# A graph layer on one core: columns copied in pairs on VectorE, and some rows fetched one by one by SP

## The chip, the cores and the metric

The kernel runs on one core of a Trainium2 chip. The metric is device time in microseconds; less is better. The core has five engines with a queue of their own: PE (matmuls), DVE (VectorE), ACT (ScalarE), POOL (GpSimd) and SP (SyncE, here only transfers). They run beside each other and are tied by semaphores alone.

## The reference

A message-passing layer over 12500 nodes and 212500 edges, 128 features, edges sorted by `dst`:

```python
x[src], edge_attr                                   # 212500 rows of 128 each
msg      = relu(concat(x[src], edge_attr) @ W_msg + b_msg)
summed   = segment_sum(msg, dst); counts = segment_sum(1, dst)
mean_msg = summed / max(counts, 1)
h        = concat(x, mean_msg) @ W_upd + b_upd
h        = layernorm(h) * gamma + beta
h        = relu(h + x)
out      = layernorm(x + h)                          # 12500 x 128, float32
```

## The kernel before

**First part.** y = x @ W_msg[0:128] + b_msg is made for all nodes in 25 pieces of 512 and stored to DRAM as `y_rows`. x transposed stays in SBUF (`x_all`, the first half of `acc`). The second half of `acc` holds smaller tiles, among them `turned_x` and `column_at`.

**Blocks.** The edges are cut into 104 blocks of 16 tiles of 128 edges; a block is 4 groups of 4 tiles. For a group, PE makes the products of the edges with W_msg[128:256] (`edge_products`, L665), DVE adds the fetched rows of y (`run_block`, L1103, the "add"), ACT takes the relu (L493), and two groups later PE sums the messages by matmul with a one-hot matrix into PSUM (`sum_group`, L690, and the counts, L694). PSUM has three banks for the products, so the products of a group wait for the add three groups earlier.

**How x[src] comes in.** For 14 of a block's 16 tiles POOL gathers 128 rows of `y_rows` each by one indirect DMA (L566). Its wait ahead of a group's gathers is that the add of two blocks earlier has read the buffer. For the last two tiles of a block the 256 columns of x transposed are copied side by side into `turned_x` (a buffer for even and one for odd blocks), during the block before; PE multiplies them by W_msg[0:128] (L667) and in place of rows the bias stands in the buffer. ACT copies 144 of the 256 columns (L464), DVE 112 (L1063), each as four bytes at an address that a register holds. The registers are filled from a list, 12 to 20 at a time (L331, TENSOR_LOAD). A column list of 1 KB a block comes from DRAM by SP (L373). These copies begin with block 6; blocks 0 to 2 are gathered from x itself and turned by PE, blocks 3 to 5 gather all 16 tiles.

**Order on DVE and ACT.** Both take the copies in pieces between their other work: per group a piece of 16 columns, the add, a piece of 12 on DVE; 20, the relu, 16 on ACT.

**Updates.** Every block finishes one tile of 120 nodes: ACT copies the sums out of PSUM (L473), DVE adds the overflow of the tile before (L1067), zeroes the bank (L940) and makes the two layer norms in three parts (`second`, `third`, `fourth`: L986 to L1031); PE multiplies by W_upd (L703 to L705). x transposed for it is fetched again (`xT_buf`), x as rows too (`x_buf`). The last three tiles are updated together after the last block.

**Order on SP.** `fetch(b)` waits for the products of block b - 2, then asks for the edges of block b (1 MB), the column list, the store of an update and the node rows of the next (L378, L373, L344, L340, L341).

Of the kernel before, what the change touches and what calls it, by code (L numbers as in the profile page):

```python
# [23 lines left out]

# [5 lines left out]
P = 128  # L30
TILES = 16
GROUP = 4
# [10 lines left out]
LISTED = 6  # L43
EPS = 1e-5
# [10 lines left out]
DVE_PARTS = tuple(sum(map(len, DVE_CHUNKS[half])) for half in range(2))  # L55
ACT_PARTS = tuple(sum(map(len, ACT_CHUNKS[half])) for half in range(2))
COUNTED = 32
SUM_LAG = 2
# [27 lines left out]
def graph_layer(nc, xT, x_rows, edgesT, src_tiles, dst_tiles, dst_rows, w_msg, b_msg, w_upd, b_upd, gamma, beta,  # L86
# [5 lines left out]
    assert F == P and 0 < REST and REST * F <= 512 and COLS >= 4 * STAGED  # L92
# [4 lines left out]
    assert 2 * SEG <= BANK and 2 * F + 1 <= BANK - WINDOW and MOST_TILES * P <= BANK - WINDOW  # L97
    assert NB % 2 == 0 and LISTED % 2 == 0 and LISTED >= 6 and ZRING <= PRODUCTS
# [6 lines left out]
    columns_dram = nc.dram_tensor("columns_of_blocks", [NB, COLUMNS], I32).ap()  # L105

    with ExitStack() as ctx:
# [25 lines left out]
        ones = sb("ones", [P, P], BF16)  # L133
        least = sb("least", [P, GROUPS])
# [14 lines left out]
        xT_buf = sb("xT_buf", [P, 2, NT])  # L149
# [12 lines left out]
        ident = sb("ident", [P, P])  # L162
        wide_dst = sb("wide_dst", [P, TILES])
# [13 lines left out]
        column_f = carve(MOST_TILES * NB).rearrange("p (a n) -> p a n", a=MOST_TILES)  # L177
        column_i = carve(COLUMNS).bitcast(I32)
# [3 lines left out]
        seg_sums = carve(2 * 2 * SEG).rearrange("p (h a n) -> p h a n", h=2, a=2)  # L182
        seg_last = carve(REST * 2 * SEG).rearrange("p (t a n) -> p t a n", t=REST, a=2)
# [46 lines left out]
        last_copied = sem("last_copied")  # L230
        roll_done = sem("roll_done")
        places_in = sem("places_in")
        numbers_made = sem("numbers_made")
        column_f_made = sem("column_f_made")
        columns_turned = sem("columns_turned")
# [5 lines left out]
        bias_rows = sem("bias_rows")  # L241
        rolled = sem("rolled")
# [42 lines left out]
        CONSTS = 7  # L285
# [20 lines left out]

        def tiles_gathered(b, s):

            tiles = tiles_with_edges(GROUPS * b + s)
            return min(tiles, GROUP - COLUMN_TILES[b % 2]) if b >= LISTED and s == GROUPS - 1 else tiles  # L310

        def has_columns(b):
            return LISTED <= b <= LAST_COLUMNS

        def column_blocks(b):
            return (b - LISTED) // 2 + 1

        def products_of(bank):
# [28 lines left out]
        def _(sp):  # L347
# [27 lines left out]
            def fetch(b):  # L375
# [13 lines left out]
                if b >= 3:  # L389
                    load_node(b - 3)  # L390
# [882 lines left out]
```

## Time and profile before

| | us |
|---|---|
| median of 3 runs | 1874.76 (1871.6 to 1884.77) |
| the profiled execution | 1873.18 |
| its span in the profile | 1871.3 |
| ACT busy | 1674.7 (89%) |
| DVE busy | 1620.7 (87%) |
| PE busy | 1586.8 (85%) |
| POOL busy | 1393.2 (74%) |

Register, semaphore and DMA-issuing instructions do not count as busy, so the idle time of an engine may still be its own work: the profile then puts it down to "issue". A wait that has another engine's line behind the arrow is a real one.

### The profile page before, as it was taken

The numbers are of one execution on the slowest core, as the hardware profiler recorded it, in microseconds if no ns is written. First come the engines' busy times: TensorE is split into PE (matmuls) and PEld (weight loads), VectorE is DVE, ScalarE is ACT, GpSimd is POOL, SyncE is SP. The second block draws the span as 40 slices with busy tenths as digits, with TensorE's granted clock in tenths as the row PEclk, the third lists the DMA queues.
The fourth block names the chain that finished last, engine by engine and source line by source line (L and its number), as shares of the span: only waits on it lengthen the run. The fifth ranks groups of instructions, "written<-read, shape, count | busy, mean of one in ns | idle before, by whom it ended". The sixth has DMA issues, their size and how long they took to land.

```text
span 1871.3 us, 53888 instructions
## 1 busy us (share of the span) xinstructions
PE 1586.8 (85%) x9686; PEld 1491.0 (80%) x9686; DVE 1620.7 (87%) x13212; ACT 1674.7 (89%) x14707; POOL 1393.2 (74%) x1478
## 2 busy tenths in 40 slices
PE   5988988988888988889888888898888888888886
PEld 5887877878787878878787878787887878787875
DVE  4489999988988898898888988988898889988986
ACT  0269999999999999999999999999999999999993
POOL 7777777777777777777777777777777777777773
PEclk8987577576767576675667576767666676767676
DMA  9744344344344344443444343443443443443442
GB/s 289 258 156 133 111 130 133 111 131 132 111 130 134 109 132 120 121 133 116 125 133 121 120 133 111 130 133 111 130 130 112 130 133 109 132 123 119 132 125 55
DMA packets 124543, 244.83 MB, mean 131 GB/s; under 512 B 44504, under 2 KB 83730, under 8 KB 110786
## 3 DMA queue, kind: packets, MB, share of 16 engines
q1 hardware_dynamic: 75337, 141.69, 22.8%
q0 software_dynamic: 46944, 96.24, 18.9%
q10 hardware_dynamic: 1921, 3.43, 0.6%
q14 instruction: 259, 2.12, 0.4%
q8 instruction: 82, 1.34, 0.3%
HBM read 228.12 MB, written 13.12 MB: 129 GB/s over the span
## 4 chain that ended last, share of the span: by engine, by line
ACT 78%; PE 7%; DVE 5%; issue 4%; ACTq 4%; DMA 1%; DVEq 0%; SPq 0%
ACT acc L464 64%; ACT msg L493 10%; ACTq L331 4%; ACT acc L473 2%; DVE acc L1063 2%; PE banks L665 2%; PE banks L690 2%; ACT stdev L454 2%; PE banks L641 1%; DMA acc<-xT 1%; PE banks L667 1%; DVE msg L1103 1%; DVEq L331 0%; PE banks L694 0%; PE banks L652 0%
## 5 line engine op out<-in xcount | busy, mean ns | idle before, releaser
L566 POOL DMA_INDIRECT rows<-y_rows,src_idx x1371 | 1299.5, 948 | 417.8 <-issue 417.8
L464 ACT ACTIVATE acc<-acc 128x4 uint8 x13968 | 1407.8, 190 | 48.2 <-issue 38.7
L1063 DVE COPY acc<-acc 128x4 uint8 x10864 | 878.0, 198 | 42.5 <-issue 36.7
L690 PE MATMUL banks<-acc,msg 128*128 128x48 f32 x3328 | 628.6, 350 | 246.9 <-ACT msg L493 219.2
L690 PEld LDWEIGHTS banks<-acc,msg 128*128 128x128 f32 x3328 | 609.4, 274 | 285.5 <-issue 284.3
L665 PE MATMUL banks<-wm,edge_buf 128*128 128x128 f32 x3328 | 704.9, 368 | 1.0 <-DVE acc L1133 1.0
L665 PEld LDWEIGHTS banks<-wm,edge_buf 128*128 128x128 f32 x3328 | 599.1, 264 | 17.6 <-issue 1.2
L493 ACT ACTIVATE msg<-msg 128x512 f32<-128x512 f32 x416 | 255.8, 615 | 57.7 <-DVE msg L897 33.4
L1103 DVE TENSOR_TENSOR msg<-banks,rows 128x512 f32<-128x512 f32 x404 | 274.6, 680 | 8.7 <-PE banks L665 6.2
L694 PE MATMUL banks<-acc,ones 128*32 128x48 bf16 x1664 | 130.0, 204 | 0.0
L667 PE MATMUL banks<-wm,acc 128*128 128x128 f32 x388 | 106.2, 370 | 0.0
L694 PEld LDWEIGHTS banks<-acc,ones 128*32 128x32 bf16 x1664 | 77.7, 104 | 30.6
L933 DVE TENSOR_TENSOR acc<-banks,dst_rel 128x768 f32<-128x768 f32 x104 | 98.8, 950 | 0.1
L667 PEld LDWEIGHTS banks<-wm,acc 128*128 128x128 f32 x388 | 90.5, 287 | 0.0
L703 PE MATMUL banks<-wu,xT_buf 128*120 128x128 f32 x204 | 78.3, 486 | 0.0
L454 ACT ACTIVATE stdev<-moments,eps 120x1 f32<-120x1 f32 (+1 forms) x206 | 58.5, 284 | 14.6 <-DVE moments L971 14.5
L473 ACT ACTIVATE acc<-banks 128x336 f32<-128x336 f32 x102 | 46.0, 451 | 24.0 <-issue 23.3
L966 DVE BATCH_NORM_STATS2 stats<-hid 120x6 f32<-120x128 f32 x204 | 60.1, 294 | 7.1 <-DVE hid L1016 0.2
L704 PE MATMUL banks<-wu,acc 128*120 128x128 f32 x210 | 65.3, 414 | 0.0
L986 DVE TENSOR_TENSOR xbeta<-x_buf,beta_b 120x128 f32<-120x128 f32 x102 | 30.5, 299 | 37.7 <-issue 37.0
L977 DVE RECIPROCAL rstd<-stdev 120x1 f32<-120x1 f32 (+1 forms) x206 | 32.1, 156 | 33.5 <-issue 29.3
L566 POOL DMA_INDIRECT rows<-y_rows,first_idx x48 | 46.2, 962 | 17.5 <-issue 17.2
(91 smaller groups left out, 755.9 us busy)
## 6 DMA issues: line engine op xcount, KB each, us to landing
edge_buf<-edgesT SPq DMA_DIRECT2D x104, 1024.0 KB
rows<-y_rows,src_idx POOLq DMA_INDIRECT x1371
acc<-xT SPq DMA_DIRECT2D x25, 256.0 KB, 5.5
y_rows<-acc SPq DMA_DIRECT2D x25, 256.0 KB, 5.3
xT_buf<-xT SPq DMA_DIRECT2D x102, 60.0 KB
x_buf<-x_rows SPq DMA_DIRECT2D x102, 60.0 KB
out<-out_buf SPq DMA_DIRECT2D x102, 60.0 KB
acc<-columns_of_blocks SPq DMA_DIRECT2D x97, 1.0 KB
```

The costliest lines, as they stand in the source:

```text
L454: act.activation(stdev[0:NT, which, 0:tiles], moments[0:NT, which, 0:tiles, 1], ACT.Sqrt, bias=eps[0:NT, :])\
L464: ins = act.activation(x_bytes[:, 4 * to:4 * to + 4], x_bytes[:, bass.ds(value - COLUMN_BASE, 4)], ACT.Copy)
L473: act.activation(seg_sums[:, t % 2, :, :].rearrange("p a n -> p (a n)"), banks[:, seg_bank(t), 0:2 * SEG], ACT.Copy).then_inc(seg_copied, 1)
L493: act.activation(msg[:, s, :], msg[:, s, :], ACT.Relu).then_inc(relu_done, 1)
L566: pool.indirect_dma_start(into[:, j * F:(j + 1) * F], None, table, bass.IndirectOffsetOnAxis(ap=indices[:, tile:tile + 1].bitcast(U32), ax ...
L665: last = pe.matmul(z, edges[:, tile * P:(tile + 1) * P], wm[:, 1, :], start=True, stop=x_cols is None)
L667: last = pe.matmul(z, x_cols, wm[:, 0, :], start=False, stop=True)
L690: pe.matmul(seg_places[:, bass.ds(place, WINDOW)], msg[:, s, j * F:(j + 1) * F], onehot[:, half, GROUP * s + j, :], start=False, stop=(j = ...
L694: last = pe.matmul(seg_places[0:COUNTED, bass.ds(place + SEG, WINDOW)], ones[:, 0:COUNTED], onehot[:, half, GROUP * s + j, :].bitcast(BF16 ...
L933: dve.tensor_tensor(onehot[:, b % 2, :, :], numbers.unsqueeze(1).to_broadcast([P, TILES, WINDOW]), dst_rel[:, b, :, :].rearrange("p g j -> ...
L1063: ins = dve.tensor_copy(x_bytes[:, 4 * to:4 * to + 4], x_bytes[:, bass.ds(value - COLUMN_BASE, 4)])
L1103: dve.tensor_tensor(msg[:, s, :], zp[:, group % ZRING, :], rows[:, slot, :], ALU.add)\
```

## The change

1. **Pairs.** DVE makes two columns of `turned_x` with one instruction: `(first_of_pair AND one) XOR other` on a tile that holds -1 and 0. Element 0 becomes `one XOR other`, element 1 `other`. At the start of the next block one XOR over 72 pairs takes the second out of the first. DVE now makes 144 columns of a block (pieces of 16 and 20) and ACT 112 (12 and 16).
2. **Single rows.** In every fifth block from 11 on (19 blocks) one tile less is gathered by POOL; its 128 rows are fetched by SP, one transfer each, 18 and 8 in every block, into buffers of their own (`rows_mixed`).
3. **Columns from block 3 on**, from a short list made early; POOL gathers 14 tiles for blocks 3 to 5. Blocks 1, 2 and 4 hold the copies for 3, 4 and 5.
4. A PSUM bank is cleared by a PE matmul with zeros (L796) in place of a DVE memset; x transposed for the update is read from `x_all` in place of `xT_buf`.
5. **The end.** The last tiles without edges are left out, the updates of block 103 are made in its groups 0 and 1, and the products of the last three tiles that need no sums are made ahead.

```diff
-DVE_CHUNKS = (((16, 12),) * 4,) * 2
-ACT_CHUNKS = (((20, 16),) * 4,) * 2
+DVE_CHUNKS = (((16, 20), (16, 20), (16, 20), (16, 20)),) * 2
+ACT_CHUNKS = (((12, 16), (12, 16), (12, 16), (12, 16)),) * 2
+ROW_FIRST = 11
+ROW_EVERY = 5
+ROWS_EDGES, ROWS_STORE = 18, 8
...
+            tiles = tiles_with_edges(GROUPS * b + s)
+            if s == GROUPS - 1 and has_columns(b):
+                tiles = min(tiles, GROUP - COLUMN_TILES[b % 2] - (b in row_blocks))
...
+            return {1: FIRST_COLUMNS, 2: FIRST_COLUMNS + 1, 3: None}.get(b, b + 1 if has_columns(b + 1) else None)
...
+                    for r in range(0, P, ROWS_LOADED):
+                        values = register_values(mybir.EngineType.SP, row_list[0:1, k % 2, r:r + ROWS_LOADED], 0, n_nodes - 1)
+                        for e, value in enumerate(values):
+                            into = rows_mixed[r + e:r + e + 1, k % 2, (GROUP - MOST_TILES - 1) * F:(GROUP - MOST_TILES) * F]
+                            sp.dma_start(into, y_dram[bass.ds(value, 1), :]).then_inc(tile_rows_in[k], 16)
+                            yield
...
                 sp.wait_ge(z_ready, GROUPS * (b - 2) + GROUPS)
                 sp.dma_start(edge_buf[:, b % 2, :], edgesT[b, :, :]).then_inc(edges_in[b % 2], 16)
+                if b >= FIRST_ROWS:
+                    some_rows(ROWS_EDGES)
...
+                if b >= FIRST_ROWS:
+                    some_rows(ROWS_STORE)
...
+            act.wait_ge(early_lists_made, 1)
+            act.dma_start(columns_dram[FIRST_COLUMNS:LISTED, :].rearrange("b (t n) -> (b t) n", n=P), early_i[0:LISTED_EARLY, :])\
+               .then_inc(early_lists_out, 16)
+            act.wait_ge(early_lists_out, 16)
...
             def copy_columns(slot, at, values):
-                for e, value in enumerate(values):
-                    to = COLS + slot * COLUMNS + at + e
-                    ins = dve.tensor_copy(x_bytes[:, 4 * to:4 * to + 4], x_bytes[:, bass.ds(value - COLUMN_BASE, 4)])
-                ins.then_inc(dve_columns[slot], 1)
+                for e in range(0, len(values), 2):
+                    one, other = (x_bytes[:, bass.ds(values[e + k] - COLUMN_BASE, 4)].bitcast(I32) for k in range(2))
+                    ins = dve.tensor_scalar(turned_bits[:, slot, at + e:at + e + 2], first_of_pair[:, :], one, other,
+                                            ALU.bitwise_and, ALU.bitwise_xor)
+                ins.then_inc(pairs_made, 1)
+
+            def part_pairs(b):
+                first, past = FIRST_COLUMN[b % 2], ACT_FIRST[b % 2]
+                dve.wait_ge(pairs_made, PAIR_PARTS * (b - FIRST_COLUMNS + 1))
+                dve.tensor_tensor(turned_bits[:, b % 2, first:past:2], turned_bits[:, b % 2, first:past:2],
+                                  turned_bits[:, b % 2, first + 1:past:2], ALU.bitwise_xor).then_inc(dve_columns[b % 2], 1)
...
-                        if b <= NB - SEGMENTS + LAG:
-                            zero_segments(seg_bank(b - LAG) - 4, seg_bank(b - LAG) - 3)
...
+            def clear_segment(t):
+                pe.wait_ge(seg_copied, t + 1)
+                pe.matmul(banks[:, seg_bank(t), 0:2 * SEG], nothing[:, 0:P], nothing[:, 0:2 * SEG], start=True, stop=True,
+                          skip_group_check=True)
...
+                    if b == NB - 1:
+                        if s == 0:
+                            third(b - LAG - 2)
+                            second(b - LAG - 1)
+                            roll(b - LAG)
+                            fourth(b - LAG - 2)
+                        if s == 1:
+                            third(b - LAG - 1)
+                            second(b - LAG)
+                            fourth(b - LAG - 1)
+                        continue
```

DVE, the seam between two blocks, before (L1103 is the add, L331 fills registers, L1063 copies columns):

```order
L1103 TENSOR_TENSOR msg<-banks,rows 128x512
L331 TENSOR_LOAD acc
L1063 COPY acc<-acc 128x4 x12
L1067 TENSOR_TENSOR acc<-acc 128x2x48
L940 MEMSET banks 128x336
L977 RECIPROCAL rstd<-stdev 120x1
L1031 TENSOR_SCALAR out_buf<-hid,moments,rstd 120x128
```

DVE, the same seam in the change (L1181 are the pairs: ISA are register instructions, L1189 is the XOR that parts them, L370 fills registers):

```order
L1181 ISA x2
L1181 TENSOR_SCALAR acc<-first_of_pair,acc 128x2
L1193 TENSOR_TENSOR acc<-acc 128x2x48
L1089 RECIPROCAL rstd<-stdev 120x1
L1146 TENSOR_SCALAR out_buf<-hid,moments,rstd 120x128
L1045 TENSOR_TENSOR acc<-banks,dst_rel 128x768
L1189 TENSOR_TENSOR acc<-acc 128x72
L370 TENSOR_LOAD acc
```

The memset is gone, the XOR stands ahead of the block's first piece, and every pair has two register instructions ahead of it where a copy had none.

SP, one block before, from the edges to the next edges:

```order
L378 DMA edge_buf<-edgesT 128x2048
L373 DMA acc<-columns_of_blocks 1x256
L344 DMA out<-out_buf 120x128
L340 DMA xT_buf<-xT 128x120
L341 DMA x_buf<-x_rows 120x128
```

SP in the change, from the last single rows of one block over its node rows to the next edges and rows (of the 26 single rows of a block three stand here; L429 are the single rows and the register instruction ahead of each):

```order
L429 ISA
L429 DMA acc<-y_rows 1x128
L378 DMA x_buf<-x_rows 120x128
L441 DMA edge_buf<-edgesT 128x2048
L429 ISA
L429 DMA acc<-y_rows 1x128
L429 ISA
L429 DMA acc<-y_rows 1x128
```

SP has the single rows between transfers that others wait for: 18 ahead of the column list and the store, 8 ahead of the node rows.

## Rows read from the trace of the kernel before

**Rows 1.** The page: busy time by engine, and the chain by engine.

```profile
PE 1586.8 (85%) x9686; PEld 1491.0 (80%) x9686; DVE 1620.7 (87%) x13212; ACT 1674.7 (89%) x14707; POOL 1393.2 (74%) x1478
...
ACT 78%; PE 7%; DVE 5%; issue 4%; ACTq 4%; DMA 1%; DVEq 0%; SPq 0%
```

**Rows 2.** Busy time by stretch: us, PE, PEld, DVE, ACT, POOL, clock, DMA, GB/s.

```profile
1000.00:1200.00 200.00, 171.33 (x1017) 160.81 (x1018) 180.21 (x1527) 191.71 (x1715) 151.24 (x161) 0.67 0.40 122
```

**Rows 3.** Waits: engine, line, releaser, us in total, times, longest.

```profile
POOL rows L566 <- issue: 444.5, 1449, 3.2
...
PE banks L690 <- ACT msg L493: 219.2, 160, 2.8
...
DVE acc L1067 <- ACT acc L473: 7.0, 28, 0.5
```

**Rows 4.** The page's groups: count, busy us, mean ns, idle before and its releaser.

```profile
L566 POOL DMA_INDIRECT rows<-y_rows,src_idx x1371 | 1299.5, 948 | 417.8 <-issue 417.8
L464 ACT ACTIVATE acc<-acc 128x4 uint8 x13968 | 1407.8, 190 | 48.2 <-issue 38.7
L1063 DVE COPY acc<-acc 128x4 uint8 x10864 | 878.0, 198 | 42.5 <-issue 36.7
...
L694 PE MATMUL banks<-acc,ones 128*32 128x48 bf16 x1664 | 130.0, 204 | 0.0
```

**Rows 5.** Timeline: start, us, instruction. Adds of blocks 3, 6, 101, last gather, last add.

```profile
97.00 0.69 DVE L1103 TENSOR_TENSOR msg<-banks,rows 128x512 f32<-128x512 f32 x1
...
137.43 0.68 DVE L1103 TENSOR_TENSOR msg<-banks,rows 128x512 f32<-128x512 f32 x1
...
1813.17 0.68 DVE L1103 TENSOR_TENSOR msg<-banks,rows 128x512 f32<-128x512 f32 x1
...
1843.76 0.94 POOL L566 DMA_INDIRECT rows<-y_rows,src_idx  x1 [0.30 <-issue]
...
1847.95 0.69 DVE L1103 TENSOR_TENSOR msg<-banks,rows 128x512 f32<-128x512 f32 x1
```

**Rows 6.** Timeline of DVE at the seam of two blocks near 1015 us.

```profile
1015.44 0.34 DVE L940 MEMSET banks<- 128x336 f32 x1
...
1017.13 1.24 DVE L1063 COPY acc<-acc 128x4 uint8 x16
1018.27 0.69 DVE L1103 TENSOR_TENSOR msg<-banks,rows 128x512 f32<-128x512 f32 x1
1018.87 0.97 DVE L1063 COPY acc<-acc 128x4 uint8 x12
1020.49 1.24 DVE L1063 COPY acc<-acc 128x4 uint8 x16 [0.65 <-issue]
```

**Rows 7.** Timeline of DVE in the update of the last three tiles.

```profile
1858.99 0.16 DVE L988 TENSOR_SCALAR inv<-banks 120x3 f32<-120x3 f32 x1 [1.89 <-PE banks L705]
...
1860.77 0.68 DVE L966 BATCH_NORM_STATS2 stats<-dst_row 120x6 f32<-120x128 f32 x3
...
1866.38 0.86 DVE L1031 TENSOR_SCALAR dst_row<-dst_row,moments,rstd 120x128 f32<-120x128 f32 x3
```

**Rows 8.** The chain in order of time, near 1830 and 1855 us: start, us, what.

```profile
1830.12 0.24 issue
1830.36 0.65 PE banks L690 x2
...
1854.99 0.04 issue
1855.03 0.57 PE banks L703
```

**Rows 9.** Timeline of SP's queue: node rows and a column list.

```profile
1007.39 0.43 SPq L341 DMA_DIRECT2D x_buf<-x_rows  x1
...
1019.28 0.22 SPq L373 DMA_DIRECT2D acc<-columns_of_blocks  x1
```

**Rows 10.** Waits of SP's queue.

```profile
SPq L383 <- ACT acc L464: 838.0, 93, 10.8
```

**Rows 11.** POOL's gathers by line: ns least/median/most, first and last start.

```profile
L566 POOL DMA_INDIRECT rows<-y_rows,src_idx x1371: 940/944/1076, 127.6 to 1843.8; - x196
```

More of the change, by code:

```diff
@@ L43 @@
 LISTED = 6
+FIRST_COLUMNS = 3
 EPS = 1e-5
@@ L688, in sum_group @@
                 pe.wait_ge(relu_done, group + 1)
-                for j in range(GROUP):
+                tiles = tiles_used(group)
+                for j in range(tiles):
                     pe.matmul(seg_places[:, bass.ds(place, WINDOW)], msg[:, s, j * F:(j + 1) * F],
-                              onehot[:, half, GROUP * s + j, :], start=False, stop=(j == GROUP - 1), skip_group_check=True)
-                for j in range(GROUP):
+                              onehot[:, half, GROUP * s + j, :], start=False, stop=(j == tiles - 1), skip_group_check=True)
@@ L694, in sum_group, with update @@
+                for j in range(tiles):
                     last = pe.matmul(seg_places[0:COUNTED, bass.ds(place + SEG, WINDOW)], ones[:, 0:COUNTED],
                                      onehot[:, half, GROUP * s + j, :].bitcast(BF16)[:, 1::2],
-                                     start=False, stop=(j == GROUP - 1), skip_group_check=True)
+                                     start=False, stop=(j == tiles - 1), skip_group_check=True)
                 last.then_inc(sums_ready, 1)
-            def update(n, parts, x_t, total, count):
+            def update(n, bank, x_t, total, count):
@@ L701, in update @@
                 pe.wait_ge(roll_done, n + 1)
-                for t, (own, summed, counted) in enumerate(parts):
-                    pe.matmul(own, x_t(t), wu[:, 0, :], start=True, stop=True, skip_group_check=True)
-                    pe.matmul(summed, total(t), wu[:, 1, :], start=True, stop=True, skip_group_check=True)
-                    last = pe.matmul(counted, count(t), ident[:, 0:1], start=True, stop=True, skip_group_check=True)
-                last.then_inc(h_ready, 1)
+                pe.matmul(banks[0:NT, bank, 0:F], x_t, wu[:, 0, :], start=True, stop=True, skip_group_check=True)
@@ L724, in _ @@
             pe.wait_ge(ident_made, 1)
+            pe.wait_ge(early_f_made, 1)
+            pe.matmul(banks[0:LISTED_EARLY, PRODUCTS, 0:P], early_f[:, :], ident[:, :], start=True, stop=True,
+                      skip_group_check=True).then_inc(early_lists_turned, 1)
             for group in range(GROUPS):
@@ L959, in update_steps @@
                 x_t, xb, r, done = (v[0:NT, :, :] for v in (x_t, xb, r, done))
-                own, summed = (banks[0:NT, bank:bank + tiles, k * F:(k + 1) * F] for k in range(2))
+                summed = banks[0:NT, bank:bank + tiles, F:2 * F]
                 counted = banks[0:NT, bank:bank + tiles, 2 * F]
```

283 lines of the change are left out of this document (182 added, 101 removed).

## The prediction

> **What bounds the kernel now.** I read the page first, then the waits, then the engines one by one. The page has ACT on 78% of the chain that ended last, and PE at 85% busy [rows 1]. In a steady stretch of 200 us ACT is busy for 191.71, POOL for 151.24 [rows 2]. POOL looks idle and is not: its idle time is "issue", its own work between gathers, and it waits for nobody [rows 3]. One gather with what lies ahead of it takes (1299.5 + 417.8) / 1371 = 1.2526 us [rows 4]. Fourteen gathers a block are 17.54 us. VectorE's first add of block 6 starts at 137.43 us, that of block 101 at 1813.17: 17.64 us a block over 95 blocks [rows 5]. So POOL works without a pause up to its last gather at 1843.76 [rows 5], has 0.1 us a block to spare, and is all but the bound itself.
>
> VectorE is the third full engine. A stretch of its queue shows 16 copies in 1018.27 - 1017.13 = 1.14 us, 0.071 us each, and gaps called "issue" where a register load stands in its queue, 0.65 us in the widest [rows 6]. Of waits for others it has 7.0 us in the whole run, on ACT's copy of the sums [rows 3]. I take its own need as 17.6 us a block. ACT never waits either; PE waits for ACT's relu, 219.2 us in all [rows 3], and has room.
>
> So three engines stand at 17.54, 17.6 and 17.64. A gain must lower all three.
>
> **ACT.** 112 columns instead of 144, each 1407.8 / 13968 = 0.101 us [rows 4]: 32 x 0.101 = 3.2 us less, 14.4 a block. ACT is no longer a bound.
>
> **POOL.** Blocks 3 to 5 gather 14 tiles instead of 16 (6 fewer), and 19 blocks (11, 16, ... 101) gather 13 instead of 14: 25 x 1.2526 = 31.3 us less, 17.29 a block on average. This holds only if POOL still never waits. At the start it may: ACT's queue now writes the early column list and waits for it ahead of turning the first rows, and copies stand in blocks 1, 2 and 4, which took none before; VectorE's first real gathered add came at 97.00, block 6 at 137.43 [rows 5]. Blocks 1 and 2 get 2 x 7.2 us of pairs on an engine that was waiting for PE there, of which I let 5 show, and block 4 some 4: block 6 starts about 9 us later (an estimate, 4 to 15). POOL is bound to the adds of two blocks before, which leaves it a loss of 0 to 8 us; I take 4.
>
> **VectorE.** 112 copies (112 x 0.071 = 7.95) go, the zeroing of a bank (0.34, 0.3 of it in its queue, [rows 6]) goes to PE, 72 pair instructions at p and one XOR (72 elements, less than that zeroing, 0.2) come: the need is 17.6 - 7.95 - 0.3 + 0.2 + 72p = 9.55 + 72p. No row shows p. From below: a copy of one column, also addressed by a register, 0.071. A pair instruction reads two per-partition operands beside its two elements. At the end three tensor_scalars with two such operands take 0.86 us, three batch-norm statistics of the same 128 elements without any 0.68 [rows 7]: 0.06 each, so 0.131. From above: each pair has two register instructions ahead of it, for the addresses. The chain shows PE, which has one such ahead of its sums, starting 0.24 us after the relu that it waited for, and 0.04 after an add where it has none [rows 8]: 0.2 us each, p = 0.53. That is a start from a standstill; in a stream the queue can work ahead, as it does in PE, which has one ahead of the counts too and not a us of idle time in front of them [rows 4]. I take p = 0.10, between the two streaming values, since the 0.071 is the row nearest in size and in addressing and the copy's 198 ns [rows 4] show that 0.127 us of each already lie beside the next one, where a fetch of operands may hide. That is the weakest number here. It gives 16.75 us, under POOL's 17.29; the two meet at p = 0.1075.
>
> On what a small instruction costs, the Trainium skill (VectorE: DVE Perf Modes, "The TRN2 errata") gives 58 cycles plus the elements at 0.96 GHz, whatever the operands; by it p would be 0.062 us as an estimate and VectorE's need 14.0, and the forecast would not move, since POOL holds it.
>
> **SP.** 26 single-row transfers a block (18 after the edges, 8 after the store), 2432 in all. The nearest row is the one-row list, 0.22 us in SP's queue; the widest is x_buf's 0.43 [rows 9]. With 0.2 for its register instruction a row is 0.42 to 0.63: 10.9 to 16.4 us, beside 1.7 that SP issues now. It waits 838.0 us for ACT's columns alone, 8.6 a block [rows 10], and elsewhere too; 10.9 + 1.7 fits into 17.29. The rows of block 11 are asked for from block 6 on and used five blocks later, and the column list for a block still leaves a block ahead. No cost. The transfer of x transposed goes; it was hidden, no gain.
>
> **PE.** One matmul over a single row and 336 columns clears a bank; it is bf16, where one of 48 columns takes 204 ns [rows 4], and even seven times that, 1.4 us, is less than the 219.2 us of waits give, 2.1 a block [rows 3]. No cost.
>
> **The end.** The last add starts at 1847.95, and 1871.3 - 1847.95 = 23.35 us follow. VectorE goes on with the last products at 1858.99, 11.0 us later [rows 5, 7]. In the change the own products are made ahead, the update of tile 102 falls into block 103, and one add takes the place of two in a row. Left are relu and sums (2 us), copy and two adds (1.3), six matmuls instead of nine (2): 5.5. So 5.5 us less (3 to 7). The last gather is 3.25 us ahead of the last add now; without an update in between I take 2.5, 0.75 less.
>
> **Sum.** -31.3 + 4 - 0.75 - 5.5 = -33.5 against the profiled run, 1873.18 (span 1871.3 and 1.9 around it): 1839.6. The median of the three runs is 1.6 above that run: **1841 us**, 1.8% less.
>
> **Rivals.**
>
> A: VectorE becomes the bound, and the kernel slower. The price is p, the point 0.115 us. Time = 1874.8 + 9 (later start, no longer hidden) + 97 x (need - 17.64) - 5.5. With p = 0.131, the need is 18.98: 2008 us. If the longer pairs let the queue work ahead of its register loads and 0.8 us of gaps go, 18.2: 1932. With the register instructions in full (p = 0.53) a block needs 47.7 us, more than twice the time. For it: VectorE has no slack at all, and the operand's 0.06 is a row. Against: the copies are bound by something that overlaps. 0.22. Between p = 0.1075 and 0.115 lies a strip of about 1842 to 1895: 0.10.
>
> B: SP becomes the bound. At 0.6 us a row and above 26 rows and 1.7 us fill 17.3; at 0.63 a block takes 18.1, and 93 blocks 75 us more than 17.29: 1915. Against: a one-row transfer has its row, at 0.22. 0.05.
>
> C: the pair instruction holds POOL up. Now a gather takes 940 ns at the least, 944 at the median and 1076 at the most [rows 11], beside 112 copies a block, so the copies do not. If one in two gathers met a pair that held it for 0.07 us, 1442 x 0.035 = 50 us: 1891; the gain is gone from 0.023 us a gather on. The Trainium skill (SBUF — State Buffer, "Who interferes with whom") has a rule by which it would: a tensor_scalar in a two-port mode keeps GpSimd from writing descriptors. By that rule the time would be the 1891 above; the row shows no sign of it so far, with copies. 0.05.
>
> D: the change moves nothing, since waits between engines (relu after add after product) set 17.6 a block. Then only the end counts: 1869. Against: ACT never waits in a steady stretch. 0.03.
>
> The forecast keeps 0.55.
>
> **Range and chances.** Low: no loss at the start and 7 at the end, 1835, and ACT and VectorE free enough to take more of POOL's landing time: 1825. High: through the strip, D, C and B and into A's milder half, 1930; beyond it lies the rest of A, some 0.15, and a little below 1825. About 1% (1856 and 1893) can be told from no change. Faster: 0.55, a third of the strip and a bit of D: 0.60. Same: the rest of the strip, D, C: 0.15. Slower: A, B: 0.25.
>
> **What would show it.** POOL's gathers at 1.25 us without a gap, 1394 of them from y_rows, the last near 1813; VectorE waiting for gathered rows in the later blocks (right), or POOL waiting (A, B). The pitch of 72 pair instructions is the test of p: under 0.108 right, over 0.115 wrong. ACT must wait for adds, 2 to 3 us a block. SP's queue shows the cost of a row. The gather's mean above 0.97 would be C. After the last add 18 us, not 23. I am wrong if a pair costs more than a copy and a half.

## The result, and the profile after

| | before | after |
|---|---|---|
| median | 1879.74 us (4 runs) | 6295.79 us (4 runs, 6295.38 to 6297.19) |
| ratio | | 3.351, interval 3.336 to 3.366 |
| span of the profiled execution | 1871.3 us | 6295.3 us |

The change makes the kernel more than three times slower. The forecast was 1841 us, and even the top of the range, 1930, is far away.

The page of the changed kernel: busy time by engine, then the chain by engine. In what follows L1181 are the pairs, and L370 fills registers.

```profile
PE 2011.5 (32%) x9794; PEld 1800.1 (29%) x9794; DVE 2855.3 (45%) x9551; ACT 1497.8 (24%) x11939; POOL 1364.1 (22%) x1455
...
issue 38%; DVEq 30%; DVE 28%; PE 1%; ACT 0%
```

Against [rows 1] the chain has moved from ACT (78%) to VectorE and its queue (the profile's DVEq), 96% with "issue". But VectorE is *busy* for only 45% of the span. Register instructions and register loads do not count as busy, so the missing time can be theirs. Who waits, in the view of waits (us in total, times, longest):

```profile
POOL rows L651 <- DVE msg L1233: 4285.5, 374, 45.1
ACT msg L563 <- DVE msg L1233: 2876.8, 401, 8.3
DVE acc L1181 <- issue: 2382.2, 775, 4.5
```

POOL, which all but never waited for another engine before [rows 3], now waits 4285.5 us for VectorE's adds (L1233), ACT 2876.8. VectorE waits for "issue". Its timeline shows where:

```profile
3005.70 0.69 DVE L1233 TENSOR_TENSOR msg<-banks,rows 128x512 f32<-128x512 f32 x1
3010.50 3.24 DVE L1181 TENSOR_SCALAR acc<-first_of_pair,acc 128x2 int32<-128x2 int32 x10 [4.12 <-issue]
3017.13 0.16 DVE L1089 RECIPROCAL rstd<-stdev 120x1 f32<-120x1 f32 x1 [3.39 <-issue]
...
3019.01 2.58 DVE L1181 TENSOR_SCALAR acc<-first_of_pair,acc 128x2 int32<-128x2 int32 x8
3021.50 0.68 DVE L1233 TENSOR_TENSOR msg<-banks,rows 128x512 f32<-128x512 f32 x1
```

One group of four takes 3021.50 - 3005.70 = 15.80 us, where a whole block took 17.64. It holds two gaps of 4.12 and 3.39 us, one ahead of the ten pairs and one behind them, where registers are loaded for the next piece, and 18 pairs at about 0.33 us. The chain in order of time names both:

```profile
3013.03 0.05 DVEq L1181
3013.07 0.05 issue
3013.13 0.20 DVE acc L1181
...
3013.74 3.34 DVEq L370
```

A pair is 0.20 us of its own, and register instructions stand between two of them (3010.50, 3010.83, 3011.16, ... in the same view: 0.326 us apart). And a load of 16 registers takes 3.34 us, **0.209 us a register**. In the stretch of the kernel before in [rows 6] the widest gap at such a load was 0.65 us. ACT has such gaps too: those at L533 sum up to 1624.8 us of "issue", against 48.2 [rows 4].

So there are two costs, neither of them sized right in the prediction: the price of a pair, and register loads that became slow though the change did not touch them.

### The profile page after: what moved, and what is told of

The parts are those of the page before. It is cut to its first block, busy times and chain, and to the rows that moved or that the text cites. A ratio compares the mean times of both kernels' runs of the same rounds, so it can differ in the third digit from the quotient of the medians.

```text
span 6295.3 us, 69404 instructions
## 1 busy us (share of the span) xinstructions
PE 2011.5 (32%) x9794; PEld 1800.1 (29%) x9794; DVE 2855.3 (45%) x9551; ACT 1497.8 (24%) x11939; POOL 1364.1 (22%) x1455
## 4 chain that ended last, share of the span: by engine, by line
issue 38%; DVEq 30%; DVE 28%; PE 1%; ACT 0%
DVEq L370 23%; DVE acc L1181 22%; DVEq L1181 7%; DVE stats L1078 1%; DVE moments L1083 1%; DVE hid L1127 1%; DVE hid L1112 1%; DVE hid L1131 0%; DVE hid L1103 0%; DVE hid L1122 0%; DVE rstd L1089 0%; DVE acc L1193 0%; DVE msg L1233 0%; DVE inv L1109 0%; DVE acc L1189 0%
## 5 line engine op out<-in xcount | busy, mean ns | idle before, releaser
L1181 DVE TENSOR_SCALAR acc<-first_of_pair,acc 128x2 int32<-128x2 int32 x7200 | 2089.8, 297 | 2646.1 <-issue 2382.2
L651 POOL DMA_INDIRECT rows<-y_rows,src_idx x1333 | 1257.1, 943 | 4533.2 <-DVE msg L1233 4240.4
L776 PE MATMUL banks<-acc,msg 128*128 128x48 f32 x3322 | 782.5, 408 | 4241.2 <-ACT msg L563 2232.9
L776 PEld LDWEIGHTS banks<-acc,msg 128*128 128x128 f32 x3322 | 720.8, 320 | 4355.0 <-issue 4355.0
L533 ACT ACTIVATE acc<-acc 128x4 uint8 x11200 | 1152.2, 190 | 1624.8 <-issue 1624.8
L563 ACT ACTIVATE msg<-msg 128x512 f32<-128x512 f32 x416 | 261.2, 628 | 2937.0 <-DVE msg L1233 2876.8
L750 PE MATMUL banks<-wm,edge_buf 128*128 128x128 f32 x3328 | 865.9, 432 | 2.4 <-issue 2.4
L750 PEld LDWEIGHTS banks<-wm,edge_buf 128*128 128x128 f32 x3328 | 741.2, 321 | 22.9 <-issue 2.8
L1233 DVE TENSOR_TENSOR msg<-banks,rows 128x512 f32<-128x512 f32 x385 | 262.7, 683 | 13.9 <-issue 6.1
L752 PE MATMUL banks<-wm,acc 128*128 128x128 f32 x400 | 120.8, 403 | 0.0
L788 PE MATMUL banks<-wu,acc 128*120 128x128 f32 x204 | 79.1, 491 | 0.0
L651 POOL DMA_INDIRECT acc<-y_rows,src_idx x19 | 17.9, 941 | 216.5 <-DVE msg L1233 216.5
L789 PE MATMUL banks<-wu,acc 128*120 128x128 f32 x204 | 64.2, 418 | 0.0
```

Of the source, the lines that this page charges most:

```text
L533: ins = act.activation(x_bytes[:, 4 * to:4 * to + 4], x_bytes[:, bass.ds(value - COLUMN_BASE, 4)], ACT.Copy)
L563: act.activation(msg[:, s, 0:used], msg[:, s, 0:used], ACT.Relu).then_inc(relu_done, 1)
L651: pool.indirect_dma_start(into[:, j * F:(j + 1) * F], None, table, bass.IndirectOffsetOnAxis(ap=indices[:, tile:tile + 1].bitcast(U32), ax ...
L750: last = pe.matmul(z, edges[:, tile * P:(tile + 1) * P], wm[:, 1, :], start=True, stop=x_cols is None)
L752: last = pe.matmul(z, x_cols, wm[:, 0, :], start=False, stop=True)
L776: pe.matmul(seg_places[:, bass.ds(place, WINDOW)], msg[:, s, j * F:(j + 1) * F], onehot[:, half, GROUP * s + j, :], start=False, stop=(j = ...
```

## The experiments

The kernel before, run beside them, took 1875.53 us (for e1 to e4), 1876.53 (e5 to e8), 1874.07 (e9 to e12) and 1872.57 (e13 to e15). e8, e9, e10 and e11 have one run each, so their times carry no interval.

### Where the register lists stand in SBUF: e1, e2, e8, e15

`carve(n)` takes the next n columns, 4 bytes each in every partition, of the free half of `acc`. Every other tile that the change adds or widens ahead of the column list and the list of places is a multiple of 16 bytes long; `early_f = carve(6)` is 24 bytes, and so both lists start 8 bytes off a multiple of 16.

**e1**, the change with its lists put back on multiples of 16 bytes (the second line keeps the list of the single rows on one, where it already stood):

```diff
-        early_f = carve(LISTED_EARLY)
+        early_f = carve(8)[:, 0:LISTED_EARLY]
...
+        carve(2)
         row_list = carve(2 * P).bitcast(I32).rearrange("p (a n) -> p a n", a=2)
```

> The change as it is, but the six columns carved for the early list are padded to eight (and two more ahead of the single rows' list), so that the column lists and PE's places again start at a multiple of 16 bytes. Theory 1, alignment: a register load from a list 8 bytes off a multiple of 16 takes 0.21 us per register (3.34 us for 16); aligned it falls back under 0.5 us. VectorE's block loses some 27 of its 60.6 us; 72 pairs of 0.33 us stay: 31 to 35 us a block, 3200 to 3600 us. Theory 2, the register instructions for the addresses slow the loads that stand behind them: nothing changes, about 6296 us, and the loads still take over 3 us. Theory 3, the single-row transfers slow them: also about 6296.

Measured: 4033.0 us, ratio 2.150 (2.145 to 2.154). 2263 us are gone with the start of the lists. That is the side of theory 1, but above its 3200 to 3600. The timeline of VectorE:

```profile
1008.33 0.69 DVE L1234 TENSOR_TENSOR msg<-banks,rows 128x512 f32<-128x512 f32 x1
1009.98 3.25 DVE L1182 TENSOR_SCALAR acc<-first_of_pair,acc 128x2 int32<-128x2 int32 x10 [0.97 <-issue]
1014.17 0.29 DVE L1099 TENSOR_TENSOR xbeta<-x_buf,beta_b 120x128 f32<-120x128 f32 x1 [0.94 <-issue]
```

The gaps of 4.12 and 3.39 have become 0.97 and 0.94, not the "under 0.5" of the expectation; the pairs are as slow as before.

**e2**, the kernel before with its column list 8 bytes off (two columns of 4 bytes ahead of it; two more ahead of the places, which so stand 16 bytes off):

```diff
+        carve(2)
         column_at = carve(2 * COLUMNS).bitcast(I32).rearrange("p (a n) -> p a n", a=2)
+        carve(2)
         places = carve(SUM_LAG + GROUPS * NB).bitcast(I32)
```

> The kernel before, with two unused columns carved ahead of the column lists (and two behind them, so that nothing else loses its alignment): the lists start 8 bytes off a multiple of 16. Theory 1, alignment: every register costs 0.21 us, ACT's block has 144 of them beside 144 copies: 30 + 17 = 44 to 50 us a block, 4300 to 5100 us in all. Theories 2 and 3: no register instructions on VectorE and ACT and no single rows here, so 1875 us.

Measured: 3864.33 us, ratio 2.060 (2.055 to 2.065), with not one instruction changed. The page's groups of ACT and VectorE (count, busy us, mean ns, idle before and its releaser):

```profile
L466 ACT ACTIVATE acc<-acc 128x4 uint8 x13968 | 1414.6, 190 | 1693.6 <-issue 1692.8
L1065 DVE COPY acc<-acc 128x4 uint8 x10864 | 848.5, 183 | 1182.7 <-issue 1180.8
```

The copies cost what they cost in [rows 4]; what was 48.2 and 42.5 us of idle time ahead of them is 1693.6 and 1182.7. The shift alone is enough. It came out 10% under the lowest figure expected: ScalarE's gaps ahead of 16 copies are 1.92 to 2.00 us, where a load of 16 took 3.34 on VectorE in the change. If the load itself costs the same on ScalarE, part of each is covered there; the price of a load on ScalarE was not read by itself.

**e8**, the same two lines with `carve(4)`: the column list 16 bytes off, the places 32.

> The kernel before with both lists that fill registers (the columns, the places of the groups) moved by 16 bytes; moved by 8 bytes the same kernel took 3864 us. If the slow register loads come from a start that is no multiple of 16 bytes, this takes the 1875 us of the kernel before. If the multiple wanted is 32 or 64 bytes, it is slow again, 3800 or above, or something between.

Measured: 1875.68 us, beside 1876.53 before. A start on a multiple of 16 bytes is enough; 32 or 64 are not needed.

**e15**, the list of places 8 bytes off, which TensorE loads 4 registers of per block. The column lists stay; the tiles behind the places, among them the one-hot matrices that the sums read, move by 8 bytes too.

> The kernel before with the list of the places of the groups alone, which TensorE loads 4 registers of per block, moved by 8 bytes; the column lists stay where they were. In the kernel that took 3864 us the column lists stood 8 bytes off, the places 16. If an odd start costs 0.209 us a register as on VectorE, TensorE loses 0.8 us a block beside waits of 2.1 us for the relu: 1875 to 1890. If a load on TensorE costs more than its share because the sums wait right behind it, 1900 to 1950.

Measured: 1880.4 us, ratio 1.0034 (1.0015 to 1.0052): 3 to 10 us, in the lower range expected. TensorE's part in the loss is small. That these few us come from its loads, and not from the tiles behind the places, is not shown.

### What a pair costs: e4, e9, e10, e11

All four are e1 with other operands in the pair. A per-partition operand is one column of SBUF that gives the instruction one value for each partition. In e4, e10 and e11 no address comes from a register, and VectorE's register loads are gone with them (in e1 their line, L371 in VectorE's queue, has 16% of the chain; in e4 all of VectorE's queue has 0%), so the *times* of these three also lack those loads. What is compared is the pitch: from the start of 8 pairs to the add behind them, by 8. Nothing that is asked for is copied in them.

e4, both columns of x at fixed addresses:

```diff
-                    one, other = (x_bytes[:, bass.ds(values[e + k] - COLUMN_BASE, 4)].bitcast(I32) for k in range(2))
+                    one, other = (x_bytes[:, 4 * (97 * e + 53 * k + at):4 * (97 * e + 53 * k + at) + 4].bitcast(I32) for k in range(2))
```

> The change with aligned lists, but each pair reads two columns at fixed addresses, so that no register instruction stands ahead of it (it leaves out the choice of the columns; all else runs, the register loads too). It prices the pair instruction itself. If the two register instructions make the 0.326 us of a pair, the pitch falls to 0.08 to 0.14 us and the time to 1840 to 1950 us. If the instruction with two per-partition operands costs it by itself, the pitch stays at 0.25 us or more, and the time over 2700 us.

e9, one column by its register, the other fixed; e10, two numbers; e11, one column at a fixed address and a number:

```diff
+                    one = x_bytes[:, bass.ds(values[e] - COLUMN_BASE, 4)].bitcast(I32)
+                    other = x_bytes[:, 4 * (97 * e + 53 + at):4 * (97 * e + 53 + at) + 4].bitcast(I32)
...
+                    one, other = 1065353216 + 4096 * e, 1048576 + at
...
+                    one = x_bytes[:, 4 * (97 * e + at):4 * (97 * e + at) + 4].bitcast(I32)
+                    other = 1048576 + at
```

> The change with aligned lists, and in every pair the first column is read at the address in its register, the second at a fixed address: one register instruction ahead of a pair in place of two, so the columns copied are not the ones asked for. Pairs with two register addresses stand 0.325 us apart, with none 0.20. Theory linear: each register instruction costs its own 0.06: 0.26 us a pair, and the kernel takes 4033 - 7056 x 0.063 = 3590 us. Theory threshold: the queue hides one of them and not two: 0.20, and 3150. Rival: what costs is that the pair must wait for a computed register at all: still near 0.32, and about 4000.

> The change with aligned lists; each pair is the same AND and XOR on two int32 elements but with two numbers in the instruction in place of the two columns of x, so nothing of x is copied. If fetching the two per-partition operands makes a pair cost 0.20 us at fixed addresses, pairs are 0.06 to 0.08 us apart here, VectorE has room and the kernel is near the 1915 us of the one with single copies, bound elsewhere (1860 to 1920). If the instruction itself costs it (integers, two operations, two elements), the pitch stays at 0.20 and the kernel at about 2243.

> As with two numbers, but the first operand is a column of x at a fixed address, the second a number. If each per-partition operand costs the same, the pitch is midway between two numbers and two columns, about 0.13 us; if one of them is free or the first carries all the cost, it is at one of the two ends (0.07 or 0.20).

VectorE's timeline, 8 pairs and what follows them. Two numbers (e10):

```profile
1001.25 0.92 DVE L1182 TENSOR_SCALAR acc<-first_of_pair 128x2 int32<-128x2 int32 x8
1001.84 0.68 DVE L1234 TENSOR_TENSOR msg<-banks,rows 128x512 f32<-128x512 f32 x1
```

One column (e11):

```profile
1002.22 1.30 DVE L1183 TENSOR_SCALAR acc<-first_of_pair,acc 128x2 int32<-128x2 int32 x8
1003.26 0.68 DVE L1235 TENSOR_TENSOR msg<-banks,rows 128x512 f32<-128x512 f32 x1
```

Two columns (e4):

```profile
1003.64 1.61 DVE L1182 TENSOR_SCALAR acc<-first_of_pair,acc 128x2 int32<-128x2 int32 x8
1005.16 0.68 DVE L1234 TENSOR_TENSOR msg<-banks,rows 128x512 f32<-128x512 f32 x1
```

Two columns, one by its register (e9):

```profile
1006.16 1.62 DVE L1183 TENSOR_SCALAR acc<-first_of_pair,acc 128x2 int32<-128x2 int32 x8
1007.69 0.68 DVE L1235 TENSOR_TENSOR msg<-banks,rows 128x512 f32<-128x512 f32 x1
```

| | columns of x read | register instructions a pair | pitch, us | time, us |
|---|---|---|---|---|
| e10 | 0 | 0 | 0.074 | 1847.31 |
| e11 | 1 | 0 | 0.130 | 1846.35 |
| e4 | 2 | 0 | 0.190 | 2243.12, ratio 1.196 (1.193 to 1.198) |
| e9 | 2 | 1 | 0.191 | 2949.51 |
| e1 | 2 | 2 | 0.311; 0.326 from pair to pair | 4033.0 |

In e1 and in the change (3021.50 - 3019.01, by 8) the measure gives 0.311, since the add behind the last pair has no register instructions ahead of it; from one pair to the next it is 0.326.

The instruction alone costs what a copy costs. **Each per-partition operand adds some 0.058 us** (0.056 and 0.060), two of them more than the instruction itself. The next register instruction is free, and a second one adds 0.135. So e9 follows the theory threshold and not the linear one; its time is below all three figures, in part since the gaps at register loads fell too (from 608.2 to 417.2 us ahead of pairs).

Of the pitches expected, e10 and e11 came out as one of their theories had it (0.06 to 0.08; 0.13), and e10's time 13 us under its range. e4 hit neither: 0.190 lies between 0.14 and 0.25, and its 2243 us between 1950 and 2700. The cost is split between the operands and the register instructions, and each theory had put it on one of them.

### The rest of the change: e3, e5, e7

**e3** is e1 with single copies in place of pairs: 112 columns on VectorE and 144 on ScalarE, as before.

```diff
-DVE_CHUNKS = (((16, 20), (16, 20), (16, 20), (16, 20)),) * 2
-ACT_CHUNKS = (((12, 16), (12, 16), (12, 16), (12, 16)),) * 2
+DVE_CHUNKS = (((16, 12),) * 4,) * 2
+ACT_CHUNKS = (((20, 16),) * 4,) * 2
...
+                for e, value in enumerate(values):
+                    to = COLS + slot * COLUMNS + at + e
+                    ins = dve.tensor_copy(x_bytes[:, 4 * to:4 * to + 4], x_bytes[:, bass.ds(value - COLUMN_BASE, 4)])
+                ins.then_inc(dve_columns[slot], 1)
```

> The change with aligned lists, and VectorE copies one by one as before (112 columns, ACT 144). Everything else of the change stays: single rows by SP, columns from block 3 on, the bank cleared by PE, the new end. Theory 1: pairs and alignment were all the loss; ACT at 17.6 us a block is the bound and only start and end differ: 1855 to 1885 us. If theory 2 holds (register instructions slow the loads) this too is 1855 to 1885, if theory 3 holds (single rows) it stays over 4000.

Measured: 1915.4 us, ratio 1.022 (1.020 to 1.025), slower than each figure that was expected. ACT has 79% of the chain. Its timeline at the start shows why: the first table load stands behind the early list, and from 85 us on copies fill every group of blocks 1 and 2.

```profile
40.37 0.26 ACTq L595 DMA_DIRECT2D columns_of_blocks<-acc  x1
44.78 0.53 ACTq L599 DMA_DIRECT2D acc<-columns_of_blocks  x2
45.33 1.28 ACT L519 ACT_TABLE_LOAD   x1 [45.33 <-DMA columns_of_blocks<-acc]
...
85.41 2.01 ACT L534 ACTIVATE acc<-acc 128x4 uint8 x20 [4.95 <-issue]
87.33 0.61 ACT L564 ACTIVATE msg<-msg 128x512 f32<-128x512 f32 x1
87.85 1.61 ACT L534 ACTIVATE acc<-acc 128x4 uint8 x16
```

Block 3 now begins at 117.59 us (97.00 in [rows 5]), block 6 at 167.49 (137.43): 30 us late.

**e5** begins the columns with block 6 again.

```diff
-FIRST_COLUMNS = 3
+FIRST_COLUMNS = 6
...
-            act.wait_ge(early_lists_made, 1)
-            act.dma_start(columns_dram[FIRST_COLUMNS:LISTED, :].rearrange("b (t n) -> (b t) n", n=P), early_i[0:LISTED_EARLY, :])\
-               .then_inc(early_lists_out, 16)
-            act.wait_ge(early_lists_out, 16)
```

> The change with aligned lists and VectorE copying one by one (112 columns, ScalarE 144), as in the 1915 us kernel, but with the columns from block 6 on again: no early list, no copies in blocks 1, 2 and 4. Single rows, PE clear and new end stay. Theory S (the start): of the 40 us by which that kernel is slower than the kernel before, 30 are lost at the start, where block 6 begins at 167.5 us instead of 137.4; then this gives 1915 - 30 = 1885, range 1878 to 1892, and block 6 begins near 137. Theory R (something steady: single rows on SP, the PE clear, the wait for the list at the block's start): the start is made up for later and this stays above 1900.

Measured: 1883.53 us, 32 less than e3, ratio to before 1.0041 (1.002 to 1.006); block 6 begins at 137.41. Theory S holds: here ScalarE has 81% of the chain, and taking columns earlier has only delayed the start.

**e7** is e5 without the single rows: `row_blocks = ()`.

> The kernel with columns from block 6 on and VectorE copying one by one (112 and 144), without the single rows: all 14 tiles of a block gathered by POOL as before. Against the kernel before only the PE clear, the node tiles read from the resident x and the new end are left. If the single rows cost something (SP's queue full, lists and edges late), this is faster than its twin with them, by up to 10 us: 1870 to 1875. If ScalarE sets the pitch in both, the two agree within 4 us. Forecast of the parts alone: PE clear nothing, end -1 to -5, so about 1870 to 1885.

Measured: 1878.67 us, ratio 1.0014 (0.999 to 1.004). With the rows (e5) and without them the medians differ by 4.9 us and the intervals overlap: at this pace the rows bring nothing, and a small cost is neither shown nor excluded. What is left of the change in e7 (PE clear, resident x, new end) is no gain that can be told from none.

### Can single copies reach POOL's pace: e6, e12, e13, e14

**e6** is e5 with 4 columns moved from ScalarE to VectorE.

```diff
+DVE_CHUNKS = (((16, 12), (16, 12), (16, 16), (16, 12)),) * 2
+ACT_CHUNKS = (((20, 16), (20, 16), (20, 12), (20, 16)),) * 2
```

> The kernel with columns from block 6 on and VectorE copying one by one, with 4 columns more on VectorE and 4 fewer on ScalarE (116 and 140): the memset that went to PE had freed 0.3 us a block there. If ScalarE's own 17.64 us a block are the bound, 4 x 0.101 = 0.4 us a block go, 98 blocks x 0.4 = 39 us at most; VectorE then has 17.6 - 0.3 + 0.28 = 17.58 and stops the gain near 17.5 to 17.6: 6 to 10 us under the same kernel with 112 and 144, near 1877 if that is at 1885. If VectorE holds the pitch already it gets slower by some 5 to 10 us instead.

Measured: **1858.6 us, ratio 0.9903 (0.9884 to 0.9923)**: 25 us under e5, more than the 6 to 10 expected, and just under 1% faster than the kernel before, with every column as the reference wants it. It keeps the change's single rows, clear on PE and end, and drops its pairs and its early columns. ScalarE was the bound, with 4 x 0.101 x 98 = 39 us to give; now VectorE has 72% of the chain. The same 4 columns moved in the kernel before itself were not tried, so what the clear on PE, which freed VectorE of its memset, has to do with the gain is open.

**e12** loads VectorE's registers for two pieces at once and moves 4 more columns.

```diff
-                            copy_columns(slot_next, at, values)
+                            copy_columns(slot_next, at, values[:chunks[k]])
+                            values = values[chunks[k]:]
...
-                        if ahead and k < len(following):
-                            values = load_columns(slot_next, at, following[k])
+                        if ahead and k == 0:
+                            values = load_columns(slot_next, at, sum(following))
```

> The 1858.6 us kernel (columns from block 6 on, VectorE 116 and ScalarE 140 single copies, single rows on SP), where VectorE is 72% of the chain and four gaps of 0.37 to 0.52 us a block stand behind register loads ahead of its update steps. Here VectorE loads the 28 to 32 registers for two pieces at once, right behind the add (4 loads a block fewer), and takes 4 more columns from ScalarE (120 and 136). If those gaps are the loads' own time and go, VectorE needs 17.43 - 1.6 + 0.28 = 16.1 us, ScalarE 16.85, and POOL's gathers with the single rows, 17.29, set the pitch: about 14 us less than before over the 98 blocks, 1845, range 1835 to 1852. If the gaps only move, into the piece behind the add, VectorE is at 17.7 and the kernel at 1885.

Measured: 2002.55 us, ratio 1.070 (1.066 to 1.073), worse than the worse theory by 118 us. Its timeline, a load of 12 registers and one of 32 behind the add:

```profile
1004.66 0.68 DVE L1218 TENSOR_TENSOR msg<-banks,acc 128x512 f32<-128x512 f32 x1
1005.26 0.95 DVE L1168 COPY acc<-acc 128x4 uint8 x12
...
1008.88 0.69 DVE L1218 TENSOR_TENSOR msg<-banks,rows 128x512 f32<-128x512 f32 x1
1010.50 2.46 DVE L1168 COPY acc<-acc 128x4 uint8 x32 [0.94 <-issue]
```

From the start of the add to the first copy behind it: 0.60 us with 12 registers, 1.62 with 32.

**e13** has the long piece behind the add, **e14** also 120 columns on VectorE:

```diff
+DVE_CHUNKS = (((12, 16), (12, 16), (12, 20), (12, 16)),) * 2
...
+DVE_CHUNKS = (((12, 20), (12, 16), (12, 20), (12, 16)),) * 2
+ACT_CHUNKS = (((20, 12), (20, 16), (20, 12), (20, 16)),) * 2
```

> The 1858.6 us kernel (VectorE 116, ScalarE 140 single copies, columns from block 6 on) with VectorE's pieces in the other order: 12 copies ahead of the add and 16 (once 20) behind it. The long register load then stands right behind the add, the short one ahead of the update steps. Theory hidden: a load right behind the 0.68 us add is covered as long as it has 20 registers or fewer, and the gaps of 0.37 to 0.52 us ahead of the update steps are the load's own time and shrink with its registers: some 0.1 us each, 0.4 us a block on an engine that is 72% of the chain; ScalarE (17.24) and POOL (17.29) come next, so 1858.6 - 10 = 1848, range 1844 to 1854. Theory threshold: what is covered ends above 12 to 16 registers (28 to 32 showed gaps of 0.94 to 1.23 us): gaps now show behind the add too, and the kernel is slower than 1858.6, by 10 to 60 us.

> The same order of pieces with 120 columns on VectorE (two pieces of 20) and 136 on ScalarE. Theory hidden: VectorE 17.43 - 0.4 + 0.28 = 17.3 us a block, level with POOL's 17.29: 1848 to 1853, no better than with 116. Theory threshold: slower than that kernel by a further 7 us or more, since two loads of 20 registers show.

Measured: e13 1859.8 us, ratio 0.9905 (0.987 to 0.994), the same as e6; e14 1915.96, ratio 1.022 (1.018 to 1.026). VectorE's timeline in e13, a load of 16 and one of 20 behind the add:

```profile
1003.25 0.68 DVE L1217 TENSOR_TENSOR msg<-banks,rows 128x512 f32<-128x512 f32 x1
1003.98 1.28 DVE L1168 COPY acc<-acc 128x4 uint8 x16
1007.00 0.94 DVE L1168 COPY acc<-acc 128x4 uint8 x12
1007.85 0.68 DVE L1217 TENSOR_TENSOR msg<-banks,rows 128x512 f32<-128x512 f32 x1
1008.83 1.61 DVE L1168 COPY acc<-acc 128x4 uint8 x20 [0.29 <-issue]
```

0.73 us with 16 registers, 0.98 with 20. But e6 also has a load of 16 behind an add, and there none of it shows:

```profile
1001.77 0.68 DVE L1217 TENSOR_TENSOR msg<-banks,rows 128x512 f32<-128x512 f32 x1
1002.37 1.28 DVE L1168 COPY acc<-acc 128x4 uint8 x16
```

That is 0.60 us, as with 12 registers. In e6 and e12 the piece ahead of the add has 16 copies, in e13 only 12. So the number of registers alone does not say what is covered: with 16 copies ahead, 12 and 16 registers show nothing and 32 show 1.02 us; with 12 ahead, 16 and 20 registers show 0.13 and 0.38. What else sets the cover was not separated. Neither theory foresaw e13's time: ahead of the update steps the gaps fell from 81.4 to 16.1 us, and what that gave the longer waits behind the add took.

e14, with one more piece of 20 in place of one of 16, is 56 us slower than e13, on the side of theory threshold (7 us or more). Four more copies (0.28 us) and the longer wait (0.25) in each of 98 blocks make 52, an estimate from these lines. That the pitch of 17.29 us cannot be reached with single copies is not shown; four tries did not.

## Why the prediction was wrong

The step that failed is VectorE's need, 9.55 + 72p = 16.75 us a block, under POOL's 17.29. Both of its terms were too small: the register loads inside the 9.55, and p.

**The register loads, taken as unchanged.** This term cost most. The gaps ahead of VectorE's pieces stood inside the 9.55. They were 1.05 us a block in the kernel before. In e1 they are (608.2 + 93.7 + 85.4) / 98 = 8.0, with loads of 16 and 20 registers next to pairs that have register instructions; which of the two makes them longer is not shown. In the changed kernel a load of 16 registers takes 3.34 us, because six columns of a new tile moved the list off a multiple of 16 bytes: 6295.79 - 4033.0 = 2263 us. No rival had this mechanism. No row of the kernel before shows it; the diff has its sign, a `carve` ahead of a list that an engine loads registers from.

On SBUF the Trainium skill (SBUF — State Buffer, "Specifications (TRN2)") gives lines of 16 bytes and a penalty for each crossing to a new one. The size agrees with e2 and e8, where 8 bytes off is slow and 16 is not; that the crossing of such a line is the cause is not shown. The price, 0.209 us a register, is this case's own.

**p, "the weakest number here".** Taken 0.10, measured 0.326. The value falls between the bounds 0.071 and 0.53, but I took it from the wrong end. Two things failed in the choice. The 0.06 us for operands was read from instructions of 128 elements [rows 7]; on two elements each operand costs 0.058, and a pair has two: 0.190, not 0.131. And "in a stream the queue can work ahead" held for one register instruction (e9: nothing) and not for two (0.135). The row that spoke for free register instructions, TensorE's counts [rows 4], has one.

The rule cited with p (the Trainium skill, VectorE: DVE Perf Modes, "The TRN2 errata", 58 cycles plus the elements) gave 0.062, an estimate. Where the pair has two numbers the trace is near it, 0.074; with two per-partition operands it does not agree, 0.190, and the measurement decides.

With the measured p and gaps rival A's own formula works: need 9.55 + 72 x 0.326 = 33.0, and 1874.8 + 9 + 97 x (33.0 - 17.64) - 5.5 = 3368; with 97 x 7.0 us of gaps, 4047. e1 took 4033. (The chances given to A and B add up to 0.27, where the prediction puts slower at 0.25.) So the mechanism of rival A, which had 0.22, decides the part without the shift. Its case "register instructions in full" came nearest, with 47.7 us a block against 33.0 of pairs and rest and 7.0 of added gaps.

**POOL, 1.2526 us a gather and the bound if the others are fast: right.** e10 and e11, whose pairs are cheap enough, put POOL on 69% and 70% of the chain and take 1847.31 and 1846.35 us. The time ahead of POOL's gathers in e11 is its own issuing but for some 10 us at the start, and never above 0.3 us a time:

```profile
POOL rows L652 <- issue: 428.1, 1404, 0.3
```

They are also the test of the whole sum: 26.8 us less than the 1874.07 beside them, where 33.5 was forecast. The two terms that were off are the next ones. One caution: they have no register loads on VectorE.

**The start, a loss of 4: measured 9.6, and by another way.** The last gather starts at 1822.01 in e10, 1843.76 in [rows 5]: 21.75 earlier, and 31.3 less of gathers should have given. Most of the difference stands at POOL's first gather from `y_rows`, in the kernel before and in e10:

```profile
66.82 0.94 POOL L566 DMA_INDIRECT rows<-y_rows,first_idx  x1 [3.20 <-issue]
```

```profile
73.84 0.94 POOL L652 DMA_INDIRECT rows<-y_rows,first_idx  x1 [9.65 <-DMA y_rows<-acc]
```

It comes 7.0 us later, held by the store of y. The prediction had POOL lose its time to the adds of two blocks before; in e10 these hold it for 1.1 us in all. Block 6 was to begin 9 us later (4 to 15) and begins 23.3 us later, against 137.43 in [rows 5]:

```profile
160.76 0.68 DVE L1234 TENSOR_TENSOR msg<-banks,rows 128x512 f32<-128x512 f32 x1
```

So both estimates of the start were too small, even with pairs that are cheap; with 144 copies a block on ScalarE (e3) block 6 is 30 us late. What of the change delays the store of y was not tested by itself; e5 and e6, without the early list, have POOL's first such gather by 66.4 us.

**The end, 5.5 less and 0.75 of landing: measured 4.4 in all.** From the last gather to the end of the span it is 23.1 us in e10, 27.5 before. The chain there shows the own products, said to be "made ahead", on the path: they wait for the second step of tile 102 and stand between the last two sums.

```profile
1824.96 1.94 PE banks L777 x8
1826.90 0.27 PE banks L781 x4
1827.17 1.58 PE banks L895 x6
```

**ACT, 14.4 us a block:** its copies hold their price, 1132.0 us for 11200 in e10, 0.101 each, and it has 1% of e10's chain. Right.

**SP, 0.42 to 0.63 us a row and no cost: near enough.** SP's queue in e3, a run of 12 single rows:

```profile
1014.44 4.79 SPq L430 DMA_DIRECT2D acc<-y_rows  x12
```

0.40 us each (in e10 18 of them took 8.54 us, 0.47 each). In e10 and e11 POOL has 69% and 70% of the chain and SP no part of it that shows, so the rows do not hold the kernel up there.

**PE clear, no cost: none shows.** e7, which holds it, stands at 1.0014 (0.999 to 1.004) of the kernel before. **Rival C: no.** In the changed kernel the gather's median stays at 944 ns [rows 11], its mean at 943 beside 72 pairs a block.

```profile
L651 POOL DMA_INDIRECT rows<-y_rows,src_idx x1333 | 1257.1, 943 | 4533.2 <-DVE msg L1233 4240.4
```

The rule cited there (the Trainium skill, SBUF — State Buffer, "Who interferes with whom") has no effect that this trace shows; whether a pair of two elements runs in a two-port mode, which that rule asks for, no run here tells.

## What to carry to other kernels

When a diff allocates a buffer ahead of others, work out where the lists that fill registers now start, and keep them on multiples of 16 bytes. Price a small instruction by its operands and by the register instructions ahead of it, not by its elements: two addresses that a register holds made two columns cost 0.326 us where two plain copies cost 0.142. And when three engines stand within 0.1 us of each other, try the split between them first: 4 columns moved gave 25 us, where the rest of the change, without its pairs and early columns, gave nothing (e5, 1.0041 of the kernel before).

## What was not expected of the hardware

- A load of 16 registers from SBUF takes VectorE 3.34 us, 0.209 a register, when the list starts 8 bytes off a multiple of 16; when it starts on one, a gap of 0.94 us is left of such a load in e1 and none behind the add in e6. ScalarE pays for such a start too (e2: 1692.8 us of gaps ahead of its copies). TensorE, with 4 registers a block, loses at most some 10 us (e15).
- An aligned load of 12 registers right behind an add of 0.68 us is hidden. Larger ones show, and how much depends on what stands ahead of the add too: 16 registers leave nothing with 16 copies there and 0.13 us with 12; 20 leave 0.38 (12 copies), 32 leave 1.02 (16 copies).
- A pair's pitch on VectorE is 0.074, 0.130 and 0.190 us with none, one and two per-partition operands, with two it is the same when one register instruction stands ahead of each pair (0.191), and 0.326 when two do.
